# A two-layer graph-attention block on eight cores: the first graph's head goes by halves of its tokens

**Profile.** One profiled execution on the slowest core, in us unless ns is written; L12 is line 12 of the kernel. 1 busy time (PEld: TensorE's weight loads), 2 busy tenths in 40 slices (PEclk: granted clock), 3 DMA queues, 4 the chain that ended last, 5 costly groups with the idle time before them and its releaser, 6 DMA issues.

```text
span 76.3 us, 1239 instructions; the slowest of 8 cores (75.6 to 76.3 us)
## 1 busy us (share of the span) xinstructions
PE 72.4 (95%) x440; PEld 65.0 (85%) x440; DVE 56.9 (75%) x171; ACT 32.2 (42%) x62; POOL 23.8 (31%) x27
## 2 busy tenths in 40 slices
PE   4999999999999999999999999999999999999950
PEld 4999997898788899999878879998888788899940
DVE  0039857979799936999886999498988978984460
ACT  0600257389999709002569885000055051405400
POOL 4003400050896000000589999400600000126400
PEclk9999999999999999999999999999999999999999
DMA  0692099988359989810000000000000000000563
GB/s 0 210 240 102 6 292 238 318 296 180 71 174 300 324 358 402 357 69 0 0 0 0 4 0 0 0 0 0 0 0 9 0 0 0 0 4 0 206 223 121
DMA packets 3174, 8.60 MB, mean 113 GB/s; under 512 B 352, under 2 KB 992, under 8 KB 2784
## 3 DMA queue, kind: packets, MB, share of 16 engines
q1 hardware_dynamic: 2880, 8.00, 33.3%
q10 hardware_dynamic: 288, 0.52, 1.9%
HBM read 7.48 MB, written 1.05 MB: 112 GB/s over the span
## 4 chain that ended last, share of the span: by engine, by line
PE 95%; DVE 1%; issue 0%; POOL 0%; POOLq 0%
PE ps L674 80%; PE ps L851 9%; PE ps L681 3%; PE ps L692 1%; DVE x L664 1%; PE ps L870 0%; POOL ones L239 0%; PE ps L846 0%; PE ps L842 0%; PE ps L838 0%; POOLq L979 0%
## 5 line engine op out<-in xcount | busy, mean ns | idle before, releaser
L216 POOL TENSOR_TENSOR rstd<-ve,neg_half 128x4 f32<-128x4 f32 x3 | 3.5, 1176 | 25.0 <-DVE ve L408 25.0
L232 POOL TENSOR_TENSOR adj_in<-adj_in,mask_all 128x512 f32<-128x512 f32 x8 | 10.1, 1300 | 1.1 <-DVE xn L428 1.1
L851 PE MATMUL ps<-ones 128*128 128x128 f32 x38 | 7.2, 379 | 1.0 <-POOL ones L239 1.0
L674 PE MATMUL ps<-vl,Ph 128*128 128x256 f32 x32 | 7.9, 281 | 0.0
L674 PE MATMUL ps<-vh,Ph 128*128 128x258 f32 x32 | 7.9, 282 | 0.0
L851 PEld LDWEIGHTS ps<-ones 128*128 128x128 f32 x38 | 7.0, 290 | 1.0 <-POOL ones L239 1.0
L237 POOL TENSOR_TENSOR x<-sv,x 128x256 f32<-128x256 f32 x4 | 3.0, 742 | 13.6 <-ACT sv L320 13.5
L674 PE MATMUL ps<-hTh,sTh 128*128 128x512 f32 x16 | 6.5, 405 | 0.0
L466 DVE TENSOR_TENSOR ps<-ps,adjT_in 128x512 f32<-128x512 f32 x8 | 5.4, 695 | 1.3 <-ACT ps L294 1.3
L674 PE MATMUL ps<-hTl,sTh 128*128 128x512 f32 x16 | 6.3, 396 | 0.0
L674 PEld LDWEIGHTS ps<-vh,Ph 128*128 128x128 f32 x32 | 6.1, 190 | 0.0
(11 more groups left out here) (149 smaller groups left out, 201.8 us busy)
## 6 DMA issues: line engine op xcount, KB each, us to landing
adj_in<-adj SPq DMA_DIRECT2D x2, 1024.0 KB, 17.5
adjT_in<-adjT SPq DMA_DIRECT2D x2, 512.0 KB, 9.0
adjT_in<-adjT SPq DMA_DIRECT2D x1, 1024.0 KB, 17.8
x_in<-x SPq DMA_DIRECT2D x1, 512.0 KB, 6.0
wqkT_sb<-wqkT SPq DMA_DIRECT2D x1, 512.0 KB, 7.4
mask_all<-nodemask SPq DMA_DIRECT2D x2, 256.0 KB, 15.6
out<-x SPq DMA_DIRECT2D x2, 256.0 KB, 2.4
out<-x SPq DMA_DIRECT2D x4, 128.0 KB, 2.0
```

Source lines behind the costliest of these rows:

```text
L216: nc.gpsimd.tensor_tensor(rstd[:], ve[:], neg_half[:], ALU.pow).then_inc(rstd_sem, 1)
L232: nc.gpsimd.tensor_tensor(adj_t, adj_t, mask_all[n.number][:], ALU.mult).then_inc(adjm_ready, 1)
L674: mm = nc.tensor.matmul(out_ap, stationary, moving, start=begins and i == 0, stop=ends and i == len(pairs) - 1)
L851: nc.tensor.matmul(ps[:, BANK_WARM, 0:P], ones[:], ones[:], start=True, stop=True)
```

**Starting point.**

| What | Value |
|---|---|
| time, median of 2 runs | 78.24 us (78.16 to 78.32) |
| the profiled execution's own time | 78.12 us |
| its span, slowest core | 76.3 us |
| busy: TensorE / VectorE / ScalarE / GpSimd | 95% / 75% / 42% / 31% |
| chain that ended last | TensorE 95%, VectorE 1% |
| warm-up on TensorE | from 0.99 us to 8.05 us |
| VectorE begins on x of the first graph | 5.09 us, after 4.1 us of idle time that x's load ended |
| TensorE from 8.05 us to 20 us | works without a break, at a granted clock of 1.00 |

**Computes.**

```python
h = jnp.maximum(_layernorm(x, axis=-1), 0.0)
x = x + _L0_gnn_ref(h, adj, Wq_w, Wq_b, Wk_w, Wk_b, Wv_w, Wv_b)
h = jnp.maximum(_layernorm(x, axis=-1), 0.0)
x = x + _L1_gnn_ref(h, adj, nodemask, Wqk, Wv)

def _L0_gnn_ref(x, adj, ...):          # attention weighted by adj
    query, keyt, value = x @ Wq_w.T + Wq_b, x @ Wk_w.T + Wk_b, x @ Wv_w.T + Wv_b
    weight = adj * jnp.exp(query @ keyt.T)
    weight = weight / jnp.sum(weight, axis=2, keepdims=True)
    return weight @ value

def _L1_gnn_ref(X, adj, mask, Wqk, Wv):
    q, k = jnp.split(X @ Wqk, 2, axis=-1)
    agg = adj @ (k * mask[:, :, None])
    w = 1/sqrt(256) * mask * jnp.einsum('bid,bid->bi', q, agg)
    return jax.nn.softmax(w, axis=1)[:, :, None] * (X @ Wv)
```

**Patch.** The first x comes in two halves: tiles 0 and 1 ahead of the weights `wq`, tiles 2 and 3 behind them on the same queue (before, both halves were issued first, on two queues). Statistics, normalising, transposes, `hT`, the projection and `sT` of the first graph are each done by halves of 256 tokens. M0 is computed behind the first half's transposes, and there are 11 warm-ups. The third VectorE-normalised tile goes to ScalarE. The statistics of the second graph, on VectorE, stand behind the last `sT_low` of the first graph; before, they stood ahead of both.

```diff
-    WARM_UPS = 19
+    WARM_UPS = 11
...
         def _(sp):
-            sp.dma_start(x_in[0][:, X_PARTS[1]], x_rows[0][:, X_PARTS[1]]).then_inc(x_landed[0][1], DMA)
+            sp.dma_start(x_in[0][:, X_PARTS[0]], x_rows[0][:, X_PARTS[0]]).then_inc(x_landed[0][0], DMA)
             sp.wait_ge(const_ready, 3)
             sp.dma_start(wq_sb[:], wq_cols).then_inc(wq_landed, DMA)
-            sp.wait_ge(stats1, T)
+            sp.dma_start(x_in[0][:, X_PARTS[1]], x_rows[0][:, X_PARTS[1]]).then_inc(x_landed[0][1], DMA)
+            sp.wait_ge(stats1, T // 2)
...
         @block.scalar
...
-            nc.scalar.dma_start(x_in[0][:, X_PARTS[0]], x_rows[0][:, X_PARTS[0]]).then_inc(x_landed[0][0], DMA)
             act.wait_ge(const_ready, 3)
             nc.scalar.dma_start(wk_sb[:], wk).then_inc(wk_landed, DMA)
 
-            normalise1(first, TILES1[3])
+            normalise_first(1, 1)
+            hT_high_half(0)
             for k in range(KD):
                 act.wait_ge(m0_psum, k + 1)
                 nc.scalar.activation(M0h[:, k], ps[:, BANK_M0 + k, 0:D], ACT.Identity).then_inc(m0h_ready, 1)
-            hT_high(first, 0)
-            hT_high(first, 1)
             act.wait_ge(wv_landed, DMA)
             nc.scalar.activation(Wvh[:, :, 0:D], wvT_sb[:], ACT.Identity).then_inc(wvh_ready, 1)
+            normalise_first(3, 2)
             act.wait_ge(bias_ready, 1)
-            sT_high(first, 0)
-            sT_high(first, 1)
+            sT_high_half(0, 0)
+            hT_high_half(1)
+            sT_high_half(0, 1)
+            sT_high_half(1, 0)
+            sT_high_half(1, 1)
             act.wait_ge(wqk_landed, DMA)
             nc.scalar.activation(wqkh[:], wqkT_sb[:], ACT.Identity).then_inc(wqkh_ready, 1)
-            normalise1(second, 0)
+            normalise1_second(0)
             v_high(first, 0)
-            normalise1(second, 1)
+            normalise1_second(1)
             v_high(first, 1)
-            normalise1(second, 2)
-            normalise1(second, 3)
+            normalise1_second(2)
+            normalise1_second(3)
...
         VectorE:
+            hT_low_half(0)
+            dve.wait_ge(x_landed[0][1], DMA)
+            stats(first, 2)
+            stats(first, 3)
+            m0_low(0)
+            moments1_half(1)
+            m0_low(1)
+            variance1_half(1)
...
             nc.vector.tensor_tensor(Wvl[:, :, 0:D], wvT_sb[:], f32(Wvh[:, :, 0:D]), ALU.subtract).then_inc(wv_ready, 1)
+            dve.wait_ge(rstd1_half, 2)
+            dve.wait_ge(mean1_ready, 2)
+            first_nmr(3)
+            normalise_first(2)
+            hT_low_half(1)
+            sT_low_half(0, 0)
+            sT_low_half(0, 1)
+            sT_low_half(1, 0)
+            sT_low_half(1, 1)
             dve.wait_ge(x_landed[1][0], DMA)
             stats(second, 0)
             stats(second, 1)
             stats(second, 2)
             stats(second, 3)
             variance1_second()
 
-            sT_low(first, 0)
             neg_mean_rstd(mom1, rstd1, nmr1, rstd1_ready, 1, nmr1_ready)
-            sT_low(first, 1)
...
         TensorE:
+            pe.wait_ge(const_ready, 3)
+            transpose_first_half(0)
             pe.wait_ge(wq_landed, DMA)
-            score_bias(0)
             pe.wait_ge(wk_landed, DMA)
             for k in range(KD):
                 accumulate(ps[:, BANK_M0 + k, 0:D + 1],
                            [(wk_rows[:, q, k * P:(k + 1) * P], wq_bq[:, q]) for q in range(KD)]).then_inc(m0_psum, 1)
-            pe.wait_ge(const_ready, 3)
-            transpose_first_h()
+            score_bias(0)
+            pe.wait_ge(hTh_ready, 1)
+            pe.wait_ge(m0_ready, 1)
+            project_high(0, 0)
             score_bias(1)
...
+            pe.wait_ge(m0_ready, 2)
+            project_high(0, 1)
+            pe.wait_ge(hTl_ready, 1)
+            project_low(0)
             pe.wait_ge(wv_ready, 2)
             pe.wait_ge(bias_ready, 1)
             values(first, 0)
+            transpose_first_half(1)
             values(first, 1)
+            pe.wait_ge(hTh_ready, 2)
+            project_high(1, 0)
+            project_high(1, 1)
+            pe.wait_ge(hTl_ready, 2)
+            project_low(1)
             values(first, 2)
             values(first, 3)
...
             scores(first, 0)
             scores(first, 1)
             transpose_second_h()
```

More of the change, by code:

```diff
@@ L69, in graph_layers_kernel @@
         m1_psum_rows = ps[:, BANK_M1, :].rearrange("p (k d) -> p k d", k=KD)
+        hT_half = [ps[:, BANK_TR + half, :].rearrange("p (k i) -> p k i", k=KD) for half in range(2)]
+        sT_half = [ps[:, BANK_SPROJ[0] + half, :].rearrange("p (k i) -> p k i", k=KD) for half in range(2)]
         def small(n, col, width):
@@ L169, in graph_layers_kernel @@
         y_by_pool, y_by_dve, stored = sem("y_by_pool"), sem("y_by_dve"), sem("stored")
-        X_PARTS, HALVES, TILES1 = (slice(0, 2), slice(2, 4)), (1, 0), (2, 3, 0, 1)
-        DVE_XN1 = T - 1
+        X_PARTS = slice(0, 2), slice(2, 4)
+        HALF_COLS = slice(0, 2 * P), slice(2 * P, 4 * P)
+        S_FIRST = 2 * KD
+        DVE_XN1 = T // 2
         ACT_XN2 = T // 2
@@ L244, in _ @@
                                     pattern=[[-1, P]], channel_multiplier=1).then_inc(const_ready, 1)
-            for half, part in enumerate(HALVES):
-                power_half(half, X_PARTS[part])
+            for half, tiles in enumerate(X_PARTS):
+                power_half(half, tiles)
             power(ve1, rstd1, var1, 1, rstd1_ready)
@@ L265, in _, with normalise1_second @@
         def _(act):
-            def normalise1(n, t):
-                act.wait_ge(nmr1_ready, n.count(1, 1))
-                nc.scalar.activation(xn[:, t], x_in[n.number][:, t], ACT.Identity, bias=nmr1[:, t:t + 1],
+            def normalise1_second(t):
+                act.wait_ge(nmr1_ready, 3)
+                nc.scalar.activation(xn[:, t], x_in[1][:, t], ACT.Identity, bias=nmr1[:, t:t + 1],
                                      scale=rstd1[:, t:t + 1]).then_inc(xn_by_act, 1)
@@ L275, in normalise2, with hT_high_half @@
                                          scale=rstd2[:, t:t + 1]).then_inc(xn2_by_act, 1)
+            def hT_high_half(half):
+                act.wait_ge(hT_psum, half + 1)
+                cols = HALF_COLS[half]
+                nc.scalar.activation(hT[0][0][:, :, cols], hT_half[half], ACT.Relu
+                                     ).then_inc(hTh_ready, 1)
             def hT_high(n, k):
@@ L279, in hT_high, with sT_high_half, sT_high_second @@
                 nc.scalar.activation(hT[n.number][0][:, k], ps[:, BANK_TR + k], ACT.Relu).then_inc(hTh_ready, 1)
-            def sT_high(n, k):
-                act.wait_ge(sT_psum, n.count(KD, k + 1))
-                nc.scalar.activation(sTh[:, k], ps[:, BANK_SPROJ[n.number] + k], ACT.Identity, bias=sbias[:, k:k + 1]
+            def sT_high_half(half, k):
+                act.wait_ge(sT_psum, half + 1)
+                cols = HALF_COLS[half]
+                nc.scalar.activation(sTh[:, k, cols], sT_half[half][:, k], ACT.Identity,
+                                     bias=sbias[:, k:k + 1]).then_inc(sTh_ready, 1)
+            def sT_high_second(k):
+                act.wait_ge(sT_psum, 2 + k + 1)
+                nc.scalar.activation(sTh[:, k], ps[:, BANK_SPROJ[1] + k], ACT.Identity, bias=sbias[:, k:k + 1]
                                      ).then_inc(sTh_ready, 1)
@@ L321, in softmax_v, with normalise_first @@
                                      ).then_inc(sv_ready, 1)
-            nc.scalar.dma_start(x_in[0][:, X_PARTS[0]], x_rows[0][:, X_PARTS[0]]).then_inc(x_landed[0][0], DMA)
             act.wait_ge(const_ready, 3)
             nc.scalar.dma_start(wk_sb[:], wk).then_inc(wk_landed, DMA)
-            normalise1(first, TILES1[3])
+            def normalise_first(t, nmr_done):
+                act.wait_ge(nmr1_ready, nmr_done)
+                nc.scalar.activation(xn[:, t], x_in[0][:, t], ACT.Identity, bias=nmr1[:, t:t + 1],
+                                     scale=rstd1[:, t:t + 1]).then_inc(xn_by_act, 1)
+            normalise_first(1, 1)
+            hT_high_half(0)
             for k in range(KD):
@@ L358, in _ @@
             nc.scalar.activation(M1h[:], m1_psum_rows, ACT.Identity).then_inc(m1h_ready, 1)
-            sT_high(second, 0)
-            sT_high(second, 1)
+            sT_high_second(0)
+            sT_high_second(1)
             nc.scalar.activation(mask_scaled[:].rearrange("p b t -> p (b t)"), mask_col, ACT.Copy,
@@ L395, in stats, with moments @@
                 nc.vector.bn_stats(st1[:, t], x_in[n.number][:, t]).then_inc(stats1, 1)
-            def variance(st, mom, ve, stats_sem, stats_done, mom_sem, mom_done, var_sem):
+            def moments(st, mom, stats_sem, stats_done, mom_sem):
                 dve.wait_ge(stats_sem, stats_done)
@@ L403, in variance @@
                                                op0=ALU.add, op1=ALU.add).then_inc(mom_sem, 1)
```

(127 more changed lines are left out.)

**Effect.** Slower: a run takes 9.9% more time than it did.

The kernel after takes 86.0 us: 1.0988 times the time before (95% interval 1.0944 to 1.1032), worked out as 1.0988 x 78.27 us. Its own executions lie between 84.77 and 90.66 us (median 86.3 us), those before between 78.16 and 78.38 us; the ratio leaves disturbed runs out. Even the shortest execution after is 6.4 us longer than the longest before. The profiled execution took 85.6 us. On its slowest core, core 3, the span is 83.8 us against 76.3 us before.

The account below looks back on a forecast made before the run. The prediction took TensorE to bound the kernel: 78.24 us, minus 0.3 us in the head, plus 3.9 us idle, gave 81.8 us. Possible slower pace behind idle stretches moved it to 82.0 us, range 80.2 to 83.6 us.

Parts of the forecast that it names:

- the chain from the projection to the transposes: VectorE's path to the second graph's transposes: 8.1 us behind the projection, beside 4.2 us of TensorE work, so 3.9 us idle.
- nothing wins the delay back: Behind the second graph's transposes, starting 3.6 us later than at 20.51 us, everything keeps its order and distance.
- the price of half clock: TensorE's idle stretches, behind the warm-up and before the second transposes, might lower its pace: 81.8 us moved to 82.0 us.
- the gain of 0.3 us in the head: First graph's head: transposes start near 7.2 us, the projection ends at 16.0 us with waits instead of 16.27 us.

**Why the direction was right and the size was wrong.**

**The main cause.** The kernel became 7.7 us slower mainly because the second graph's layer-norm statistics were put behind the first graph's last sTl in VectorE's list. TensorE then stands idle for 3.9 us ahead of the second graph's transposes, and behind that its clock is at half for some microseconds. With the statistics alone put back ahead, the kernel took 80.7 us instead of 86.0 us; the same with 19 warm-ups in both kernels, 79.7 us instead of 85.3 us. In the kernel before, the same move alone made 82.5 us out of 78.2 us. So the place of the statistics carries 5.3 to 5.6 of the 7.7 us.

**Right: the chain from the projection to the transposes.** It goes from the end of the first graph's projection over sTh and sTl (the high and low part of its result), the second graph's statistics and its normalising to the second graph's transposes. It was forecast at 8.1 us, against 4.2 us of TensorE work beside it, so 3.9 us of idle time. It took 8.34 us (17.07 to 25.41 us), with 3.93 us of idle time. Its links hold too: sTh and sTl took 1.87 us (1.65 us forecast), the statistics up to nmr 3.34 us (3.35 us), the normalising 3.08 us (3.07 us).

**Right: nothing wins the delay back.** With the wait filled by useless matmuls, so that the clock stayed up, the stretch from the transposes to the end took 55.8 us, as long as before the change.

**Wrong: the price of half clock, the term that was most mis-sized.** The prediction said that the idle stretches, behind the shorter warm-up and ahead of the second graph's transposes, "might lower TensorE's pace for a while" and gave 0.2 us to both. On the slowest core the granted clock was 0.50 (1.2 GHz) from about 24.0 us, some 2.5 us into the idle stretch, to 30.8 us, and the stretch behind the transposes took 2.6 us longer. Filling the wait kept the clock at 1.00 behind it, took the 2.6 us off that stretch, and brought the kernel from 86.0 to 83.9 us. By the two times the term is 2.1 us, but the heads of the two differ: on the slowest core of the filled run the transposes began 1.0 us later. In the trace of the kernel before, TensorE never idled there and the clock stood at 1.00, so it held no price for such a gap; the slower pace itself it did show, in its first warm-ups (421 ns a record, against 275 ns for the last). The Trainium skill, "TensorE: Matmul & The Clock Gate", section "HAM oscillation — how this bites in real kernels", describes a kernel in which the wait for data sends the clock back to half, so that the next work starts cold. The traces agree, with the 0.50 above behind 3.93 us; a wait of 2.5 us, in the kernel before with the statistics late, did it on five cores of eight.

**Wrong: the gain of 0.3 us in the head.** The head is all that stands ahead of tile 2's values; on the slowest core it lost 0.8 us. M0, the product of the query and key weights, took 3.16 us there instead of 1.98 us. The 11 warm-ups ended on that core before the clock had risen: none took less than 421 ns a record, where the last of the 19 before took 275 ns. The other seven cores of that execution had M0 in about 1.9 to 2.0 us, and their second transposes began at 23.9 to 24.8 us, near the 24.1 us forecast; but the slowest core sets the time. With the statistics ahead, 19 warm-ups instead of 11 made M0 take under 2 us on every core and were worth 1.0 us. The prediction counted the shorter warm-up as freed time, and what it does to the pace only within those 0.2 us.

**The sum.** On the slowest core, against the slowest before: 0.8 us in the head, 4.1 us more between tile 2's values and the transposes, 2.6 us at half clock, together the 7.5 us between the spans of 76.3 and 83.8 us. The forecast had -0.3, 3.9 and 0.2 us. With the statistics ahead and 19 warm-ups, 1.4 us are left against the kernel before. Two waits, 0.41 us for M0l (the low part of M0) and 0.56 us for the last normalised tile of the second graph, are seen ahead of the transposes; how much each costs was not measured.

**What to carry to other kernels.**

When one engine's list is reordered to start something sooner, look at which item moved to the end of it: here four statistics, 1.40 us together, behind a projection by halves, became a chain of 8.3 us beside 4.2 us of TensorE work. Price a new idle stretch on TensorE at its length plus the half clock that can follow (here the wait went from 3.93 to 0.54 us with the statistics ahead, and filling it was worth 2.1 us), and read warm-up matmuls as what brings the clock up for the first real work, not as spare time: they have to last until it has risen on the slowest core. On eight cores the slowest one decides, so a pace that fails on one core in a run is paid in full.

**What the runs showed that I had not expected.**

- The fall of the clock is a matter of each core and execution. With the same idle stretch of 2.5 us on all eight cores, in the kernel before with the statistics late, it fell on five and not on three, and from the transposes to the end the five took 57.4 to 57.6 us, the three 55.9 us.
- A granted clock of 1.00 at the start of a trace doesn't prove full pace. On the slowest core after, the profile's page has 1.00 during the warm-ups and M0, yet no warm-up record is shorter than 421 ns and M0 took 3.16 us; with the statistics moved back ahead, another core took 3.54 us for M0 with 0.50 shown. The durations are the surer reading there.
